# Tower of a fused model: three of the four outer products ahead of the convolution, one PSUM bank per piece of the MLP, and at the tower's end the last sequence's norm ahead of the pair's

## The chip, the cores and the metric

One program runs on all 8 cores of one Trainium2 chip, each on 4 of the 32 sequences, with no exchange between cores. The metric is the device time in microseconds (us) of the slowest core, over the whole program. Before the change it is 235.85 us, the median of 3 runs (235.81 to 236.12).

A core has five engines, each with its own queue that is worked off in order: TensorE (PE in the profile: matmuls and transposes, with its weight loads as PEld), VectorE (DVE), ScalarE (ACT), GpSimd (POOL) and SyncE (SP, which issues the DMAs). They wait for each other on counting semaphores. A matmul writes its result into PSUM, which has 8 banks; VectorE and ScalarE read it from there.

## The reference, cut to what matters

All is fp32. `x` gives the coefficients of a state-space kernel; its output `h` has 32 sequences of 128 positions and width 1024.

```python
h = tok(x)                                  # (32, 128, 1024)
y = layernorm(h) @ Win.T + bin              # to width 128
for layer in range(4):
    z = silu(layernorm(y) * w1 + b1)
    y = y + sconv(z) * scl                  # a causal convolution: one complex pole for each channel
    z = layernorm(y) * w2 + b2
    y = y + silu(z @ W1.T + c1) @ W2.T + c2 # 128 -> 512 -> 128
h = h + layernorm(y) @ Wout.T + bout        # back to width 1024
h = h + experts(layernorm(h))               # a base product, a router, 2 of 8 low-rank experts
```

## The kernel before, in words

The program has three parts: the state-space kernel and the first projection (to about 97 us of the profiled execution), the tower, which is the loop over the layers (97 to 160 us), and the output projection with the experts (160 to 234 us). The change lies in the tower.

A core has 4 sequences (C = 4) and 4 layers (NL = 4), hence 16 units `k`; unit `k` is sequence `k % 4` in layer `k // 4`. Units go through four stages in 19 slots: in slot `t` the first stage works on unit `t`, the second on `t - 1`, the third on `t - 2`, the fourth on `t - 3` (`slots`, and `stage[q]` in each engine's `slot`). The order within a slot is written out by hand, once for each engine. Every sequence keeps its 128 x 128 stream `y` in one PSUM bank (`STREAM` = 2, 3, 6, 7), and results are added there by matmuls that accumulate.

- First stage (unit `t`): norm 1. VectorE takes statistics of the stream (`st`, `mv`), ScalarE adds the epsilon (`ve`), GpSimd raises to the power of -0.5 (`rs`), VectorE normalises (`xn`, w = 0). TensorE transposes it into bank 0 (`turned(k, 0)`), and ScalarE applies weight, bias and SiLU (`act_s`).
- Second stage (unit `t - 1`): the convolution as two scans over the positions. VectorE and GpSimd multiply `act_s` by tables (`uc`, `us`), VectorE scans and multiplies again (`scan_c`, `scan_s`), and TensorE transposes both into the stream (two matmuls against the identity; in the first layer a third one, of `res`, opens the stream's accumulation).
- Third stage (unit `t - 2`): norm 2 in the same way (w = 1), the transpose into bank 1 (`turned(k, 1)`), and ScalarE's weight and bias (`zb`).
- Fourth stage (unit `t - 3`): the MLP. The hidden width of 512 is four pieces of 128 (`FC` = 4). `hidden` makes the four pieces from `zb`; ScalarE applies bias and SiLU to each (`hid`); `outer` multiplies each piece by its part of W2 and adds it to the stream (the four outer products).

The pieces lie two in a bank, pieces 0 and 1 in bank 4 and pieces 2 and 3 in bank 5 (`HIDDEN`), and ScalarE reads a piece only when TensorE is done with both of its bank. TensorE's order in a slot is: four hidden pieces, a matmul for the bias `b2`, outer products 0 and 1, the convolution, `turned` of the third stage, outer products 2 and 3, `turned` of the first stage.

GpSimd has, at the end of each slot from slot 4 on, one subtraction of 128 x 580 numbers (`wbl`, `rest_chunk`), which prepares a split weight for the last part and waits for the second stage's last multiplication.

At the tower's end (slots 16 to 18; `LAST_PAIR0` is 16) the last norm of the first two sequences (the pair, j = 0) begins while the other two are still in the tower: `front_statistics(0)` takes the statistics (`bsf`, `mvf`, `vef`), GpSimd's `front_rstd(0)` the power (`rsf`), `front_norm(0)` normalises (`xz`), `front_turned(0)` transposes, ScalarE makes `zf` and `zh`, VectorE `zl`, and `front_wout(0)` is the first product with Wout. In the kernel before, VectorE does `front_statistics(0)` at the end of slot 16 and `front_norm(0)` in slot 17 ahead of norm 2 of the last unit, and GpSimd does `front_rstd(0)` first in slot 17.

Of the kernel before, what the change touches and what calls it, by code (L numbers as in the profile page):

```python
# [16 lines left out]
P = 128  # L17
BATCH, L = 32, 1024
C = BATCH // CORES
H = 128  # L20
D = 128
NL = 4
FC = 4
# [22 lines left out]
LAST_PAIR0 = (NL - 1) * C + 4  # L46
# [19 lines left out]
HIDDEN = (4, 5)  # L66
# [24 lines left out]
def wait(eng, semaphore, value):  # L91

    if value > 0:
        eng.wait_ge(semaphore, value)
# [33 lines left out]
    return 2 if s == 1 else 0  # L128


def hidden_at(f):

    return HIDDEN[f // 2], f % 2 * P


def normed(stage):
# [5 lines left out]
def build_program(nc, x1, x2, params, vecs_in, bin_in, win_t, w1_t, w2_t, b2_in, wout_t, wcat_t, bbase_in,  # L142
                  lora_b, out):
    with ExitStack() as ctx:
# [211 lines left out]
        def _(pool):  # L356
# [71 lines left out]
            for n in ON_POOL:  # L428
                last = rotation(n)
# [33 lines left out]
            def front_rstd(j):  # L463
                pool.wait_ge(f_ve, j + 1)
                tt(rsf[:, j], vef[:, j], powers[:, 0, 0:2], ALU.pow).then_inc(f_rs, 1)

            def slot(t, stage):
                if t == LAST_PAIR0 + 1:
                    front_rstd(0)
                k = stage[1]  # L470
                if k is not None:
                    c, lay, u = seqs[k]
                    pool.wait_ge(t_s[0], k + 1)
                    wait(pool, t_ss, k - 1)
                    tt(us[:, u], act_s[:, u], sin_t[:, lay], ALU.mult).then_inc(t_us, 1)
                w = normed(stage)
                if w is not None:
                    pool.wait_ge(t_ve, t + 1)
                    tt(rs[:, t % 2, w], ve[:, t % 2, w], powers[:, 0, w], ALU.pow).then_inc(t_rs, 1)
                if t < 3:  # L480
                    pool.wait_ge(t_xn[0], t + 1)
                for i in quarters_in(t):
                    rest(i)
                if t >= 4 and k is not None:

                    pool.wait_ge(t_ms, k + 1)
                for i in chunks_in(t):
                    rest_chunk(i)
# [18 lines left out]
        def _(act):  # L507
# [137 lines left out]
            def slot(t, stage):  # L645
                w = normed(stage)
                if w is not None:
                    for k, w_ in [(stage[q], q // 2) for q in (0, 2) if stage[q] is not None]:
                        act.wait_ge(t_mv[w_], k + 1)

                    wait(act, t_rs, t - 1)
                    a(ve[:, t % 2, w], mv[:, t % 2, w, 1], ACT.Copy, bias=EPS).then_inc(t_ve, 1)
                k = stage[3]
                if k is not None:
                    c, lay, u = seqs[k]
                    wait(act, t_w2, k - 1)
                    for f in range(FC):
                        bank, at = hidden_at(f)

                        act.wait_ge(t_w1, FC * k + f // 2 * 2 + 2)  # L660
                        a(hid[:, u, f], psum[:, bank, at:at + H], ACT.Silu, bias=vec(B1 + lay * FC + f)).then_inc(t_hid, 1)  # L661
                if t == 2:

                    act.wait_ge(w_sum, 2)
                    a(wsum[:, LATE_COLUMNS], psum[:, LATE_BANK, :], ACT.Copy, scale=float(L)).then_inc(w_sums, 1)
                for i in leading_in(t):
                    leading(i)
                k = stage[2]
                if k is not None:
                    c, lay, u = seqs[k]  # L670
                    act.wait_ge(t_tp[1], k + 1)
                    wait(act, t_w1, FC * (k - 1))
                    a(zb[:, u], psum[:, 1, 0:H], ACT.Identity, bias=vec(LN2B + lay),  # L673
                      scale=vec(LN2W + lay)).then_inc(t_s[1], 1)
                k = stage[0]
                if k is not None:
                    c, lay, u = seqs[k]
                    act.wait_ge(t_tp[0], k + 1)
                    wait(act, t_us, k - 1)
                    wait(act, t_uc, k - 1)  # L680
                    a(act_s[:, u], psum[:, 0, 0:H], ACT.Silu, bias=vec(LN1B + lay),  # L681
                      scale=vec(LN1W + lay)).then_inc(t_s[0], 1)
                if t == LAST_PAIR0 + 1:
                    front_z(0)
# [34 lines left out]
        def _(dve):  # L719
# [204 lines left out]
            last = BATCHES - 1  # L924
# [52 lines left out]
            def slot(t, stage):  # L977
                norms = [(stage[q], q // 2) for q in (0, 2) if stage[q] is not None]
                k = stage[1]
                for n in reversed(norms):  # L980

                    if n[1] or t == 0 or t >= C:
                        statistics(*n)
                for n in reversed(norms):
                    aggregate(*n)
                if k is not None:
                    c, lay, u = seqs[k]
                    if k == 0:
                        dve.wait_ge(s_tab, 2)
                    dve.wait_ge(t_s[0], k + 1)  # L990
                    tt(uc[:, u], act_s[:, u], cos_t[:, lay], ALU.mult).then_inc(t_uc, 1)
                if k is not None:
                    modulus = cols[:, 6, lay:lay + 1].broadcast_to([P, H])
                    dve.wait_ge(t_uc, k + 1)

                    wait(dve, t_conv, k - 1)
                    v.tensor_tensor_scan(scan_c[:, u], modulus, uc[:, u], cols[:, 12, lay:lay + 1], ALU.mult,  # L997
                                         ALU.add).then_inc(t_sc, 1)
                if k is not None:
                    dve.wait_ge(t_us, k + 1)  # L1000
                    v.tensor_tensor_scan(scan_s[:, u], modulus, us[:, u], cols[:, 13, lay:lay + 1], ALU.mult,  # L1001
                                         ALU.add).then_inc(t_ss, 1)
                if k is not None:
                    dve.wait_ge(t_sc, k + 1)
                    tt(scan_c[:, u], scan_c[:, u], cos_s[:, lay], ALU.mult).then_inc(t_mc, 1)
                    if k == 0:
                        dve.wait_ge(s_tab, 3)
                    dve.wait_ge(t_ss, k + 1)
                    tt(scan_s[:, u], scan_s[:, u], sin_s[:, lay], ALU.mult).then_inc(t_ms, 1)  # L1009
                for b, c in PIECES_IN.get(t, ()):  # L1010
                    block_residual(b, [c])
                if t == LAST_PAIR0 + 1:
                    front_norm(0)
                for n in reversed(norms):
                    normalise(t, *n)
                if t == LAST_PAIR0 + 2:
                    front_zl(0)
                    front_x0(0, 0)
                    front_xl(0, 0)
                    front_x0(0, 1)  # L1020
                    front_x0(1, 1)
                if t + 1 < C:

                    block_residual(NB - 1, [t + 1])
                    statistics(t + 1, 0)
                if t == LAST_PAIR0:
                    front_statistics(0)


            def front_statistics(j):  # L1030
                dve.wait_ge(t_w2, (NL - 1) * C + 2 * (j + 1))
# [10 lines left out]
            def front_norm(j):  # L1042
                dve.wait_ge(f_rs, j + 1)
                wait(dve, f_tp, j)
                for b in range(2):
                    ins = ts(xz[:, b], psum[:, STREAM[2 * j + b], 0:D], mvf[:, j, b, 0:1], rsf[:, j, b:b + 1], ALU.subtract, ALU.mult)
                ins.then_inc(f_xn, 1)
# [120 lines left out]
        def _(pe):  # L1168
# [130 lines left out]
                wait(pe, t_s[w], k)  # L1299
                nc.tensor.transpose(psum[:, w, 0:H], xn[:, w, u], ident[:]).then_inc(t_tp[w], 1)  # L1300

            def hidden(k):
                c, lay, u = seqs[k]
                pe.wait_ge(t_s[1], k + 1)
                for f in range(FC):
                    bank, at = hidden_at(f)
                    if f % 2 == 0:

                        wait(pe, t_hid, FC * (k - 1) + f + 2 if k else 0)
                    mm(psum[:, bank, at:at + H], w1[:, lay, f * P:(f + 1) * P], zb[:, u], start=True,  # L1310
                       stop=True).then_inc(t_w1, 1)

# [9 lines left out]
            def slot(t, stage):  # L1322
                last, k = stage[3], stage[1]
                if last is not None:
                    hidden(last)
                    c, lay, u = seqs[last]
                    mm(psum[:, STREAM[c], 0:D], ident[:, 0:1].broadcast_to([P, H]), b2[:, lay], start=False, stop=False,
                       skip_group_check=True)
                    if t == LAST_PAIR0 + 2:
                        front_wout(0)  # L1330

                        pe.wait_ge(t_hid, FC * NL * C)
                        front_wout(1)
                    outer(last, (0, 1))
                if k is not None:
                    c, lay, u = seqs[k]
                    if lay == 0:
# [8 lines left out]
                if stage[2] is not None:  # L1346
                    turned(stage[2], 1)
                if last is not None:
                    outer(last, (2, 3))
                if stage[0] is not None:  # L1350
                    turned(stage[0], 0)
                if t < 2:
# [163 lines left out]
```

## Time and profile before

| | |
|---|---|
| median of 3 runs | 235.85 us |
| the profiled execution | 236.22 us |
| its span, slowest core | 234.4 us (cores 233.1 to 234.4) |
| PE busy | 206.2 us, 88% |
| DVE busy | 195.8 us, 84% |
| ACT busy | 133.7 us, 57% |
| POOL busy | 77.2 us, 33% |
| largest line in the chain that ended last | L1386, 7% (products of the experts) |
| L1317, the outer products, in that chain | 3% |

The profile comes from one execution and its slowest core, core 5. The span runs from the first instruction to the last; the time of an execution holds 1.8 us more around it. An fp32 matmul stands as two passes, so that eight rows of one line are four matmuls. A row's duration overlaps with that of the next row on TensorE; the distance of the starts is what one pass takes from the queue. Behind a row stands in brackets how long the engine had been idle before it, and whose work ended that.

### The profile page before, as it was taken

The page shows a single profiled execution, that of the slowest core. Times are in us where ns is not written, and L with a number is a line of the kernel's source. Part 1 is how long each engine was busy: PE and PEld are TensorE (multiplying, and loading weights), DVE is VectorE, ACT ScalarE, POOL GpSimd, SP SyncE. Part 2 cuts the span into 40 slices and gives each one's busy share as a digit, 9 for nine tenths or more (in the row PEclk, how much of TensorE's full clock was granted, in tenths as well). Part 3 has the DMA queues.
Part 4 walks back from the last instruction along what each step waited for, and adds up shares of the span by engine and source line. Part 5 has one row for each costly group of instructions (what it writes and reads, how often), then busy time and mean ns, then how long its engine had stood idle before and what let it go on. Part 6 is the DMA issues. An engine that isn't in the chain of part 4 may idle for free.

```text
span 234.4 us, 4455 instructions; the slowest of 8 cores (233.1 to 234.4 us)
## 1 busy us (share of the span) xinstructions
PE 206.2 (88%) x1566; PEld 177.6 (76%) x1566; DVE 195.8 (84%) x515; ACT 133.7 (57%) x342; POOL 77.2 (33%) x123
## 2 busy tenths in 40 slices
PE   0559995998989899779999999989899999999991
PEld 0534575988989897348888888878799999899890
DVE  4999999999999997898898898863979795776851
ACT  5989997897483847357788878754250210301000
POOL 7850000000000001354878788779140120310400
PEclk9999999799999999999999999999999999999997
DMA  4999991000000000000000000000000300202002
GB/s 105 294 309 335 287 366 43 0 3 0 3 3 0 3 1 4 1 0 0 0 3 1 3 1 0 3 1 0 0 3 0 89 3 0 89 4 89 0 0 89
DMA packets 5861, 12.53 MB, mean 53 GB/s; under 512 B 592, under 2 KB 3536, under 8 KB 5328
## 3 DMA queue, kind: packets, MB, share of 16 engines
q1 hardware_dynamic: 5840, 12.26, 16.9%
q8 instruction: 12, 0.20, 0.3%
q14 instruction: 9, 0.07, 0.1%
HBM read 10.16 MB, written 2.10 MB: 52 GB/s over the span
## 4 chain that ended last, share of the span: by engine, by line
PE 58%; DVE 24%; ACT 5%; DMA 4%; issue 4%; SPq 1%; POOL 1%; POOLq 0%; DVEq 0%; ACTq 0%
PE psum L1386 7%; PE psum L1388 7%; PE psum L1387 7%; PE psum L1179 5%; PE psum L1247 4%; DMA wraw<-wcat_t 4%; PE psum L1248 4%; PE psum L1317 3%; DVE scan_c L997 3%; DVE much_d L312 3%; DVE fine_d L315 3%; PE psum L1343 3%; ACT act_s L681 3%; PE psum L1263 3%; DVE scan_s L1001 2%
## 5 line engine op out<-in xcount | busy, mean ns | idle before, releaser
L1247 PE MATMUL psum<-much_d,fine_d 128*64 128x64 f32 x256 | 32.3, 229 | 2.7 <-DVE much_d L883 2.7
L1386 PE MATMUL psum<-wbh,xh 128*128 128x324 f32 (+1 forms) x96 | 33.4, 348 | 0.9 <-DVE xl L1080 0.9
L1388 PE MATMUL psum<-wbh,xl 128*128 128x324 f32 (+1 forms) x96 | 32.5, 338 | 0.0
L1387 PE MATMUL psum<-wbl,xh 128*128 128x324 f32 (+1 forms) x96 | 32.5, 338 | 0.0
L1248 PE MATMUL psum<-much_d,fine_d 128*64 128x64 f32 x256 | 31.6, 226 | 0.0
L1247 PEld LDWEIGHTS psum<-much_d,fine_d 128*64 128x64 f32 x256 | 26.0, 142 | 4.2 <-DVE much_d L883 3.5
L435 POOL TENSOR_TENSOR rsk<-rsk,powers 128x3 f32<-128x3 f32 (+1 forms) x2 | 1.4, 716 | 79.0 <-DVE rsk L897 79.0
L619 ACT ACTIVATE kt<-psum 64x256 f32<-64x256 f32 (+1 forms) x32 | 18.9, 592 | 14.5 <-PE psum L1248 14.3
L1248 PEld LDWEIGHTS psum<-much_d,fine_d 128*64 128x64 f32 x256 | 26.0, 143 | 0.0
L461 POOL TENSOR_TENSOR wbl<-wraw,wbh 128x580 fp32r<-128x580 f32 x16 | 22.6, 1416 | 5.2 <-DVE scan_s L1009 4.7
L1317 PE MATMUL psum<-w,hid 128*128 128x128 f32 x128 | 21.3, 291 | 0.5 <-ACT hid L661 0.5
L1179 PE MATMUL psum<-wraw,over_l 128*128 128x512 f32 (+1 forms) x48 | 19.1, 547 | 2.6 <-DMA wraw<-wcat_t 2.6
L312 DVE TENSOR_TENSOR much_d<-xw,far_d 128x512 f32<-128x512 f32 x32 | 20.6, 684 | 0.1
L315 DVE TENSOR_TENSOR fine_d<-tab_d 128x512 f32<-128x512 f32 x32 | 20.6, 684 | 0.0
L1386 PEld LDWEIGHTS psum<-wbh,xh 128*128 128x128 f32 x96 | 18.1, 189 | 2.4 <-issue 1.1
L1388 PEld LDWEIGHTS psum<-wbh,xl 128*128 128x128 f32 x96 | 18.0, 188 | 1.4
L661 ACT ACTIVATE hid<-psum,vecs 128x128 f32<-128x128 f32 x64 | 18.2, 369 | 1.5 <-PE psum L1310 0.2
L1387 PEld LDWEIGHTS psum<-wbl,xh 128*128 128x128 f32 x96 | 18.1, 188 | 1.3
L1310 PE MATMUL psum<-zb,w 128*128 128x128 f32 x128 | 18.5, 288 | 0.4 <-ACT zb L673 0.3
L1317 PEld LDWEIGHTS psum<-w,hid 128*128 128x128 f32 x128 | 17.7, 194 | 1.2 <-ACT hid L661 0.7
L1310 PEld LDWEIGHTS psum<-zb,w 128*128 128x128 f32 x128 | 15.5, 191 | 3.9 <-ACT zb L673 3.8
L502 POOL TENSOR_TENSOR rso<-rso,powers 128x1 f32<-128x1 f32 x4 | 2.6, 646 | 39.5 <-DVE rso L1104 39.5
(248 smaller groups left out, 506.8 us busy)
## 6 DMA issues: line engine op xcount, KB each, us to landing
wraw<-wcat_t SPq DMA_DIRECT2D x4, 1160.0 KB, 15.2
w<-w_t SPq DMA_DIRECT2D x2, 1024.0 KB, 23.2
out<-h SPq DMA_DIRECT2D x8, 162.0 KB, 4.2
out<-h SPq DMA_DIRECT2D x4, 188.0 KB, 2.8
winm<-win_t SPq DMA_DIRECT2D x1, 512.0 KB, 6.3
woraw<-wout_t SPq DMA_DIRECT2D x1, 512.0 KB, 13.0
lbraw<-lora_b SPq DMA_DIRECT2D x1, 512.0 KB, 13.3
bbase<-bbase_in SPq DMA_DIRECT2D x1, 512.0 KB, 14.5
```

The lines of the kernel that those rows point to most:

```text
L312: yield tt(dst.rearrange("p h (a c) -> p h a c", c=C), xw[:, part, t, :].unsqueeze(2).broadcast_to(wide_x), far[:, part, :, t].rearrange(" ...
L315: yield tt(dst.rearrange("p h (b a) -> p h b a", a=8), near[:, part, 0, t].unsqueeze(2).broadcast_to(wide_p), near[:, 1 - part, 1, t].unsq ...
L461: tt(wbl[:, k, n], wraw[:, k, n], wbh[:, k, n].bitcast(F32), ALU.subtract).then_inc(w_lo, 1)
L619: ins = a(dst, src, ACT.Copy)
L1179: ins = mm(psum[:, bank, 0:cols_.stop - cols_.start], over_l[:], wraw[:, k, cols_], start=(k == 0), stop=(k == A - 1))
L1247: mm(o, fine_d[:, s % DB, 0, h], much, start=True, stop=False)
L1248: ins = mm(o, fine_d[:, s % DB, 1, h], much, start=False, stop=True)
L1310: mm(psum[:, bank, at:at + H], w1[:, lay, f * P:(f + 1) * P], zb[:, u], start=True, stop=True).then_inc(t_w1, 1)
L1317: ins = mm(psum[:, STREAM[c], 0:D], hid[:, u, f], w2[:, lay, f], start=False, stop=(f == FC - 1), skip_group_check=True)
L1386: mm(dst, xh[:, u, k, :], wbh[:, k, o:o + n], start=(k == 0), stop=False)
L1387: mm(dst, xh[:, u, k, :], wbl[:, k, o:o + n], start=False, stop=False)
L1388: return mm(dst, xl[:, u, k, :], wbh[:, k, o:o + n], start=False, stop=(bank == 4 and k == A - 1))
```

## The change

Three edits, which have no matmul, activation or vector instruction more or less.

TensorE runs outer products 0, 1 and 2 ahead of the convolution, and only the product of piece 3 between the two transposes. Each piece of the MLP lies in a bank of its own: piece 0 in the upper part of bank 1, piece 1 in bank 4, piece 2 in bank 5, piece 3 in the upper part of bank 0 (the last unit keeps the old places). ScalarE then waits for one piece instead of for the bank's two. Piece 3 waits until ScalarE has read the first stage's transpose from bank 0. The waits of `hidden` for `hid` go, since the outer products wait for all of it. At the end, VectorE takes norm 2 of the last unit ahead of the pair's norm, both in the statistics and in the normalising, and GpSimd its power ahead of the pair's.

```diff
-def hidden_at(f):
-
-    return HIDDEN[f // 2], f % 2 * P
+def hidden_at(k, f):
+
+    return ((1, P), (4, 0), (5, 0), (0, P))[f] if k < NL * C - 1 else (HIDDEN[f // 2], f % 2 * P)
...
             def slot(t, stage):
-                if t == LAST_PAIR0 + 1:
-                    front_rstd(0)
...
                     tt(rs[:, t % 2, w], ve[:, t % 2, w], powers[:, 0, w], ALU.pow).then_inc(t_rs, 1)
+                if t == LAST_PAIR0 + 1:
+                    front_rstd(0)
...
-                        bank, at = hidden_at(f)
-
-                        act.wait_ge(t_w1, FC * k + f // 2 * 2 + 2)
+                        bank, at = hidden_at(k, f)
+                        act.wait_ge(t_w1, FC * k + (f + 1 if k < NL * C - 1 else f // 2 * 2 + 2))
...
                 if t == LAST_PAIR0 + 1:
-                    front_norm(0)
+                    front_statistics(0)
                 for n in reversed(norms):
                     normalise(t, *n)
+                if t == LAST_PAIR0 + 1:
+                    front_norm(0)
...
-                if t == LAST_PAIR0:
-                    front_statistics(0)
...
-            def hidden(k):
+            def hidden(t, k):
...
-                    bank, at = hidden_at(f)
-                    if f % 2 == 0:
-
-                        wait(pe, t_hid, FC * (k - 1) + f + 2 if k else 0)
+                    bank, at = hidden_at(k, f)
+                    if bank == 0:
+
+                        pe.wait_ge(t_s[0], min(t, NL * C))
...
-                    hidden(last)
+                    hidden(t, last)
...
-                    outer(last, (0, 1))
+                    outer(last, (0, 1, 2))
...
                 if last is not None:
-                    outer(last, (2, 3))
+                    outer(last, (3,))
```

TensorE's queue in one slot from the middle of the tower, before (`psum<-zb,w` are the hidden pieces, `psum<-w,hid` the outer products, `scan_c` and `scan_s` the convolution, `psum<-ident,xn` the two transposes; t_s2 and t_xn2 belong to norm 2, t_s1 and t_xn1 to norm 1):

```order
L1310 MATMUL psum<-zb,w 128x128 [waits t_hid,t_s2]
L1310 MATMUL psum<-zb,w 128x128
L1310 MATMUL psum<-zb,w 128x128 [waits t_hid]
L1310 MATMUL psum<-zb,w 128x128
L1327 MATMUL psum<-b,ident 128x128
L1317 MATMUL psum<-w,hid 128x128 [waits t_hid] x2
L1343 MATMUL psum<-ident,scan_c 128x128 [waits t_mc]
L1345 MATMUL psum<-ident,scan_s 128x128 [waits t_ms]
L1300 MATMUL psum<-ident,xn 128x128 [waits t_s2,t_xn2]
L1317 MATMUL psum<-w,hid 128x128 [waits t_hid] x2
L1300 MATMUL psum<-ident,xn 128x128 [waits t_s1,t_xn1]
```

And the same slot of the changed kernel, whose lines stand one lower:

```order
L1309 MATMUL psum<-zb,w 128x128 [waits t_s2]
L1309 MATMUL psum<-zb,w 128x128 x2
L1309 MATMUL psum<-zb,w 128x128 [waits t_s1]
L1326 MATMUL psum<-b,ident 128x128
L1316 MATMUL psum<-w,hid 128x128 [waits t_hid] x3
L1342 MATMUL psum<-ident,scan_c 128x128 [waits t_mc]
L1344 MATMUL psum<-ident,scan_s 128x128 [waits t_ms]
L1299 MATMUL psum<-ident,xn 128x128 [waits t_s2,t_xn2]
L1316 MATMUL psum<-w,hid 128x128 [waits t_hid]
L1299 MATMUL psum<-ident,xn 128x128 [waits t_s1,t_xn1]
```

One outer product has moved from the space between the two transposes to the place ahead of the convolution, the hidden pieces have lost their waits for `hid`, and the fourth has a new one for `act_s`.

VectorE's queue at the tower's end, from the last unit's convolution on, before (`bsf`, `mvf`, `vef` are the pair's statistics, `xz` its normalising; `st`, `mv`, `xn` norm 2 of the last unit):

```order
L1009 TENSOR_TENSOR scan_s<-scan_s,sin_s 128x128 [waits t_ss]
L974 TENSOR_SCALAR xn<-psum,mv,rs 128x128 [waits t_tp2,t_rs]
L1033 BN_STATS bsf<-psum 128x6 [waits t_w2]
L1033 BN_STATS bsf<-psum 128x6
L1037 BN_AGGR mvf<-bsf 128x2 [waits f_bn]
L1037 BN_AGGR mvf<-bsf 128x2
L1040 TENSOR_SCALAR vef<-mvf 128x2 [waits f_mv]
L963 BN_STATS st<-psum 128x6 [waits t_conv]
L968 BN_AGGR mv<-st 128x2 [waits t_bn2]
L1046 TENSOR_SCALAR xz<-psum,mvf,rsf 128x128 [waits f_rs]
```

And in the changed kernel:

```order
L1009 TENSOR_TENSOR scan_s<-scan_s,sin_s 128x128 [waits t_ss]
L974 TENSOR_SCALAR xn<-psum,mv,rs 128x128 [waits t_tp2,t_rs]
L963 BN_STATS st<-psum 128x6 [waits t_conv]
L968 BN_AGGR mv<-st 128x2 [waits t_bn2]
L1032 BN_STATS bsf<-psum 128x6 [waits t_w2]
L1032 BN_STATS bsf<-psum 128x6
L1036 BN_AGGR mvf<-bsf 128x2 [waits f_bn]
L1036 BN_AGGR mvf<-bsf 128x2
L1039 TENSOR_SCALAR vef<-mvf 128x2 [waits f_mv]
L974 TENSOR_SCALAR xn<-psum,mv,rs 128x128 [waits t_tp2,t_rs]
```

The last unit's statistics and its `xn` have gone ahead of the pair's `bsf` and `xz`; `xz` comes behind the rows shown.

## Rows read from the trace of the kernel before

**Rows 1.** Windows: tower's middle, last part (us; PE, PEld, DVE, ACT, POOL; clock).

```profile
113.58:151.41 37.83, 37.19 (x265) 32.08 (x265) 33.37 (x122) 30.84 (x88) 30.21 (x34) 1.00 0.01 1
160.21:230.00 69.79, 67.88 (x418) 62.74 (x418) 52.60 (x140) 13.58 (x25) 17.02 (x14) 1.00 0.09 26
```

**Rows 2.** Chain that ended last, one slot (start us, us, what).

```profile
117.02 0.47 ACT act_s L681
...
119.87 0.45 PE psum L1317 x4
120.31 0.12 PE psum L1300
...
120.46 0.47 ACT act_s L681
```

**Rows 3.** Timeline of that slot and the next (start us, us, engine).

```profile
119.24 1.41 POOL L461 TENSOR_TENSOR wbl<-wraw,wbh 128x580 fp32r<-128x580 f32 x1 [0.35 <-DVE scan_s L1009]
...
119.56 0.31 PE L1300 MATMUL psum<-ident,xn 128*128 128x128 f32 x1
...
119.70 0.61 PE L1317 MATMUL psum<-w,hid 128*128 128x128 f32 x4
...
119.91 0.46 ACT L673 ACTIVATE zb<-psum,vecs 128x128 f32<-128x128 f32 x1 [0.41 <-PE psum L1300]
...
120.42 1.16 PE L1310 MATMUL psum<-zb,w 128*128 128x128 f32 x8
...
120.90 0.20 ACT L652 ACTIVATE ve<-mv 128x2 f32<-128x2 f32 x1
120.95 0.29 DVE L991 TENSOR_TENSOR uc<-act_s,turn_t 128x128 f32<-128x128 f32 x1
121.00 0.56 POOL L475 TENSOR_TENSOR us<-act_s,turn_t 128x128 f32<-128x128 f32 x1 [0.35 <-ACT act_s L681]
121.23 1.15 ACT L661 ACTIVATE hid<-psum,vecs 128x128 f32<-128x128 f32 x4
...
121.65 0.75 PE L1317 MATMUL psum<-w,hid 128*128 128x128 f32 x4
...
122.45 0.49 PE L1343 MATMUL psum<-ident,scan_c 128*128 128x128 f32 x2
```

**Rows 4.** Timeline of slot 3, the first with an MLP.

```profile
106.07 0.46 ACT L673 ACTIVATE zb<-psum,vecs 128x128 f32<-128x128 f32 x1 [0.44 <-PE psum L1300]
...
106.42 0.45 ACT L681 ACTIVATE act_s<-psum,vecs 128x128 f32<-128x128 f32 x1
...
107.38 1.12 ACT L661 ACTIVATE hid<-psum,vecs 128x128 f32<-128x128 f32 x4
...
108.36 0.39 PE L1341 MATMUL psum<-res,ident 128*128 128x128 f32 x2
```

**Rows 5.** Timeline of the tower's end, slots 16 to 18.

```profile
153.62 1.41 POOL L461 TENSOR_TENSOR wbl<-wraw,wbh 128x580 fp32r<-128x580 f32 x1 [0.49 <-DVE scan_s L1009]
...
154.74 0.50 DVE L1033 BATCH_NORM_STATS2 bsf<-psum 128x6 f32<-128x128 f32 x2 [0.87 <-PE psum L1317]
...
155.80 0.70 POOL L465 TENSOR_TENSOR rsf<-vef,powers 128x2 f32<-128x2 f32 x1 [0.77 <-DVE vef L1040]
...
156.53 0.73 DVE L1046 TENSOR_SCALAR xz<-psum,mvf,rsf 128x128 f32<-128x128 f32 x2 [0.40 <-POOL rsf L465]
157.18 0.40 DVE L974 TENSOR_SCALAR xn<-psum,mv,rs 128x128 f32<-128x128 f32 x1
...
158.67 0.56 ACT L690 ACTIVATE zf<-psum,vecs 128x256 f32<-128x256 f32 x1 [0.20 <-PE psum L1364]
...
160.21 0.39 PE L1377 MATMUL psum<-zh,woh 128*128 128x256 f32 x1 [0.31 <-DVE zl L1051]
```

**Rows 6.** Timeline of slot 1.

```profile
99.27 0.46 POOL L475 TENSOR_TENSOR us<-act_s,turn_t 128x128 f32<-128x128 f32 x1 [0.21 <-ACT act_s L681]
99.30 0.58 DVE L991 TENSOR_TENSOR uc<-act_s,turn_t 128x128 f32<-128x128 f32 x1
```

## Prediction

> **What bounds the kernel now.** I read the stages first. In the tower's middle the windows show TensorE busy for 37.19 of 37.83 us at the full clock (1.00, the 2.4 GHz level), and VectorE for 33.37 [rows 1]. A reader should not take this for a TensorE bound: the row counts overlapping passes, and the third view shows gaps. In the last part TensorE is busy for 67.88 of 69.79 us; there it is the bound, so that what the tower saves moves that part forward as a whole.
>
> Second the chain of waits. In the tower it is a loop, one turn for each slot: from `act_s` at 117.02 to the next at 120.46, 3.44 us [rows 2]. From `act_s` it runs on VectorE through the scans to the convolution and norm 2, then along TensorE's queue: the transpose of norm 2, four passes of the outer products (0.45 us, so 0.11 a pass), the transpose of norm 1, and `act_s` again.
>
> Third the timeline of a slot [rows 3]. I count from the transpose of norm 2 at 119.56, called 0. The outer products start at 0.14, `zb` at 0.35, the hidden pieces at 0.86, `act_s` at 0.90, `hid` at 1.67, outer products 0 and 1 at 2.09, the convolution at 2.89, and the next transpose of norm 2 at 3.44. `act_s` to that transpose takes 2.54, and it is VectorE's work. The row of products 0 and 1 runs 0.75, its last pass starts 0.28 before its end, at 2.56, and frees the queue at 2.67: 0.22 before the convolution, just the room of one more product.
>
> **The steady slot.** One outer product is two passes, 0.22 us. Taken from between the transposes, it lets the transpose of norm 1 end 0.22 earlier, and `act_s` could begin at 0.68. Then ScalarE is late next: `zb` stands ahead of `act_s` in its queue. In slot 3, where the transposes stand back to back, `act_s` begins 0.35 after `zb` [rows 4]. So `act_s` begins at 0.35 + 0.35 = 0.70 instead of 0.90. The 2.54 behind it have the same instructions in the same order, so I take them as they are: the slot becomes 2.54 + 0.70 = 3.24, which is 0.20 less.
>
> VectorE's statistics for norm 1 wait for the last outer product, which ends 0.22 earlier too, so that VectorE's room before `uc` does not shrink. GpSimd is idle for 0.35 before `us` [rows 3]; 0.15 of it remain. Its `wbl` ends at 120.65, which is 3.63 after `act_s`; the next `uc` would come 3.24 + 0.49 = 3.73 after it, 0.10 later.
>
> **Does the third product fit ahead of the convolution?** Here the banks decide. Today `hid` starts 0.81 after the hidden pieces, since both pieces of bank 4 (four passes) must be there. With a bank for each, two passes do, 0.22 less: 0.86 + 0.59 = 1.45. `ve` is not in the way: it starts 0.44 after `act_s`, at 1.14, and takes 0.20. The four activations take 1.15 and the last 0.37, so they start 0.26 apart, and the third ends at 1.45 + 0.52 + 0.37 = 2.34. Its product frees TensorE some 0.38 later: today the second piece ends at 121.23 + 0.26 + 0.37 = 121.86, and the row of its products starts at 121.65 and runs 0.75 less the last pass's 0.28, so the last pass starts at 122.12 and the next may start 0.11 later, at 122.23 or 0.37 behind the piece. That makes 2.72. The convolution's data are there at 2.89 - 0.20 = 2.69. The 0.03 cost nothing: the convolution's first two passes take 0.49 today against 0.39 for two passes in a stream [rows 3, 4], so that coming straight behind a product gives back 0.10.
>
> The bounds: the trace shows no slot with a bank for each piece. At best `hid` starts behind `ve` at about 1.25, which gains nothing further since ScalarE's 0.70 decides. At worst it starts as today at 1.67; the product then frees TensorE at 2.94, 0.25 late, of which 0.10 come back: the slot is 3.39 and gains 0.05 only. I take 1.45, as the wait removed is read from the code and the passes from rows. The new wait of piece 3 for `act_s` costs nothing: `act_s` ends at 0.70 + 0.46 = 1.16, and piece 3 comes six passes after 0.86, at 1.52. If that cover were gone, the bias matmul and all products behind it would wait. The waits for `hid` taken out of `hidden` were long met.
>
> **The first two slots.** Slots 3 and 4 still hold the matmul of `res` ahead of the convolution, two passes (0.22). In slot 3 `hid` starts at 107.38, the third product would free TensorE 1.27 later at 108.65, `res` at 108.87. Today `res` stands at 108.36 and the convolution follows about 0.3 later: some 0.2 late, less the 0.10. In slot 4 about as much. I take 0.19 for both.
>
> **The sum up to the last `act_s`.** Thirteen slots (3 to 15) have both an MLP and a norm 1: 13 x 0.20 = 2.60, less 0.19: 2.4 us.
>
> **The tower's end** [rows 5], in times of before. Today `bsf` starts at 154.74 when the outer products of unit 13 end, `rsf` follows at 155.80, `xz` runs from 156.53 to 157.26, and `xn` of the last unit stands behind it, to 157.58. The transpose of `xn`, two outer products and only then the transposes of `xz` follow on TensorE, and `zf` starts at 158.67. After the change `st` and `mv` of the last unit go into the 0.87 us that VectorE waits ahead of `bsf`; `bsf` stays where it is, and so do `vef` and, on GpSimd, `rsf`: `rs` for `xn` waits there for `wbl` to end at 155.03 and is done by 155.6, before `rsf` at 155.7. So `xn` runs while GpSimd makes `rsf`, and its transpose and the outer product of piece 3 are through when `xz` ends, now at about 157.2. The transposes of `xz` follow at once: 0.05 to start, 0.11 and 0.28 for two passes, 0.04 to ScalarE: `zf` at 157.65 in place of 158.67, 1.0 us earlier. From `zf` to the first product with Wout (1.54 us, 160.21) nothing has changed. The bound from below is nothing gained, if `xz` is late by as much. That the last unit's MLP begins earlier as well costs nothing, since TensorE waits for `zl` then.
>
> **Total:** 2.4 + 1.0 = 3.4 us. The profiled execution took 236.22 us, its span 234.4; 3.4 less are 232.8 and 231.0. The execution lies 0.37 above the median of 235.85, so for the median I predict 232.4 us.
>
> **Rivals.**
> - The third product makes the convolution late. Two passes early were not what `hid` waited for; it starts at 1.67 and the slot is 3.39. 13 x 0.05 - 0.19 + 1.0 = 1.5: 234.4. For it: my count leaves only 0.1 of room. Against: `hid` follows TensorE's passes, not `ve`.
> - The end pays nothing: `xz` still comes last, behind a `wbl` of GpSimd or behind TensorE's queue. 2.4 alone: 233.4.
> - No change. In slot 1 `us` began 0.03 ahead of `uc`, and `uc` took 0.58 [rows 6]; in the tower `uc` begins 0.05 ahead and takes 0.29 [rows 3]. If the shorter slot turns that order round, or lets `wbl` run into `uc`, each slot gets 0.29 back: 3.53, or 0.09 more than today, and 13 x 0.09 + 0.19 - 1.0 = 0.4 more: 236.2. Against it: VectorE's room ahead of `uc` stays. The Trainium skill, page SBUF — State Buffer, section Who interferes with whom, has the rule behind this: a VectorE instruction with two SBUF inputs and a GpSimd instruction that reads SBUF share a port, and whichever issues first blocks the other for its whole length. The rows of slot 1 agree. By that rule alone a slot could not fall below 3.14, where `wbl` meets `uc`; 3.24 stays above.
> - Slower. Activations on pieces in separate banks no longer overlap, and each takes its whole 0.37; `hid` starts at 1.67. The third product then frees TensorE at 1.67 + 1.11 + 0.37 = 3.15, 0.46 late, less 0.10: the slot is 3.60, 0.16 longer. 13 x 0.16 + 0.19 - 1.0 = 1.3: 237.1. It decides from a convolution 0.36 late. Against it: the step from piece 1 to piece 2 changes the bank today, and the four still take 1.15.
>
> **Chances.** Forecast 0.64, late convolution 0.14, end without gain 0.10, no change 0.06, slower 0.06. A measurement of this kernel tells about 0.2%, 0.47 us. Faster: 0.64 + 0.14 + 0.10 = 0.88. The range reaches from 231.8 (a slot of 3.20 and 1.1 at the end) to 234.5, which takes in the late convolution.
>
> **What the profile will show.** Right: `act_s` every 3.24 us; `act_s` 0.35 behind `zb`; `hid` about 0.59 behind the hidden pieces; three outer products ahead of a convolution that starts with no gap; the transposes of `xz` straight behind `xz`; `zf` to the first product with Wout unchanged; and the last part as long as before. Wrong: slots of 3.39 or more with TensorE waiting for `hid` ahead of the third product, `uc` at 0.5, or a longer last part.

## The result, and the profile after

The changed kernel takes 232.54 us (232.48 to 233.14) against 235.94 us for the kernel before beside it; the ratio is 0.9863, with a 95% interval of 0.9841 to 0.9884. In a later call it was 232.72 us against 236.08 us, 0.9855 (0.9838 to 0.9871). These medians and those below are of undisturbed executions: one of the first four of the changed kernel (296.49 us; the median of all four is 232.84 us) and one each of e2, of e6 and of the later call's kernel before are left out. So the change saves 3.2 to 3.4 us, where 3.4 were forecast.

The traces say where. The table has, for each run, the median over its eight cores of four distances: from the start of the first `act_s` to that of the last (the fifteen slots), on to `zf`, on to the first product with Wout, and on to the last instruction of TensorE; then the three kinds of slot. The labels are those of the experiments below.

| | slots | to `zf` | to Wout | last part | slots 3, 4, later |
|---|---|---|---|---|---|
| before | 52.64 | 7.26 | 1.53 | 69.10 | 3.71, 3.44, 3.44 |
| after | 50.16 | 6.20 | 1.79 | 69.09 | 3.53, 3.38, 3.23 |
| e1: order alone | 51.42 | 6.91 | 1.66 | 69.09 | 3.53, 3.50, 3.34 |
| e2: banks alone | 52.66 | 7.26 | 1.53 | 69.06 | 3.71, 3.44, 3.44 |
| e3: end alone | 52.64 | 6.39 | 1.79 | 69.09 | 3.71, 3.44, 3.44 |
| e4: order and banks | 50.15 | 6.81 | 1.66 | 69.09 | 3.53, 3.38, 3.23 |
| e5: after, one `wbl` later | 50.15 | 6.20 | 1.53 | 69.10 | 3.53, 3.38, 3.23 |
| e6: after, bias first | 50.05 | 6.20 | 1.79 | 69.09 | 3.53, 3.28, 3.23 |
| e7: after, `res` first | 49.99 | 6.20 | 1.79 | 69.09 | 3.51, 3.23, 3.23 |
| e8: after, all three | 49.99 | 6.20 | 1.53 | 69.10 | 3.51, 3.23, 3.23 |

After against before: 2.48 us less in the slots, 1.06 less up to `zf`, 0.26 more from there to Wout, nothing in the last part. That is 3.28 us.

A steady slot of the changed kernel, from its timeline (start, duration, engine, line, operation, in brackets the idle time before and who ended it); it answers to [rows 3]:

```profile
118.89 1.42 POOL L461 TENSOR_TENSOR wbl<-wraw,wbh 128x580 fp32r<-128x580 f32 x1 [0.35 <-DVE scan_s L1009]
...
119.21 0.31 PE L1299 MATMUL psum<-ident,xn 128*128 128x128 f32 x1
...
119.36 0.39 PE L1316 MATMUL psum<-w,hid 128*128 128x128 f32 x2
...
119.56 0.46 ACT L673 ACTIVATE zb<-psum,vecs 128x128 f32<-128x128 f32 x1 [0.43 <-PE psum L1299]
...
119.92 0.45 ACT L681 ACTIVATE act_s<-psum,vecs 128x128 f32<-128x128 f32 x1
...
120.07 1.16 PE L1309 MATMUL psum<-zb,w 128*128 128x128 f32 x8 [0.22 <-ACT zb L673]
...
120.39 0.29 DVE L991 TENSOR_TENSOR uc<-act_s,turn_t 128x128 f32<-128x128 f32 x1
120.44 0.56 POOL L473 TENSOR_TENSOR us<-act_s,turn_t 128x128 f32<-128x128 f32 x1
120.65 1.14 ACT L661 ACTIVATE hid<-psum,vecs 128x128 f32<-128x128 f32 x4
...
121.28 0.83 PE L1316 MATMUL psum<-w,hid 128*128 128x128 f32 x6
...
121.58 0.26 DVE L1005 TENSOR_TENSOR scan_c<-scan_c,cos_s 128x128 f32<-128x128 f32 x1
...
121.95 0.43 PE L1342 MATMUL psum<-ident,scan_c 128*128 128x128 f32 x2
...
122.22 0.39 PE L1344 MATMUL psum<-ident,scan_s 128*128 128x128 f32 x2
...
122.44 0.31 PE L1299 MATMUL psum<-ident,xn 128*128 128x128 f32 x1
```

Count from the transpose of norm 2 at 119.21. `zb` comes at 0.35 as before, but the row of outer products between the transposes has two passes instead of four, and `act_s` follows at 0.71, which is 0.36 behind `zb` (0.55 in [rows 3]). The hidden pieces begin at 0.86, `hid` at 1.44. Three products (six passes) start at 2.07, the convolution stands straight behind them at 2.74, and the next transpose comes at 3.23. The convolution's second half (L1344) starts 0.38 behind the end of VectorE's last multiplication for its first half (121.58 + 0.26 = 121.84, 122.22). In the kernel before it was 0.38 too (122.14 + 0.26 = 122.40, 122.78):

```profile
122.14 0.26 DVE L1005 TENSOR_TENSOR scan_c<-scan_c,cos_s 128x128 f32<-128x128 f32 x1
...
122.78 0.39 PE L1345 MATMUL psum<-ident,scan_s 128*128 128x128 f32 x2
```

So VectorE's data still set the convolution, although its row now starts without a gap.

TensorE's busy time needs care here. Eleven slots of the changed kernel and the last part, by windows (length; then PE, PEld, DVE, ACT, POOL busy, clock, DMA share and GB/s), against [rows 1]:

```profile
113.45:149.00 35.55, 33.17 (x264) 30.89 (x264) 33.33 (x122) 29.44 (x89) 30.03 (x34) 1.00 0.01 2
156.99:226.80 69.81, 67.91 (x418) 62.73 (x418) 52.61 (x140) 13.30 (x24) 17.02 (x14) 1.00 0.09 26
```

The same matmuls at the same granted clock (1.00, the 2.4 GHz level) now keep TensorE busy for 33.17 us where 37.19 were counted. Short waits between passes count as busy: four passes of the outer products take 0.61 us in a stream and 0.75 where they wait for `hid`, both in [rows 3], and the whole row counts. After the change the waits are fewer, and the one for `zb` (0.22) stands open as idle time. So "98% busy" before was no bound of the tower. VectorE's 33.3 us did not move. The last part keeps its length.

The tower's end, from the timeline, against [rows 5]:

```profile
152.16 0.46 DVE L1032 BATCH_NORM_STATS2 bsf<-psum 128x6 f32<-128x128 f32 x2
...
153.19 0.70 POOL L465 TENSOR_TENSOR rsf<-vef,powers 128x2 f32<-128x2 f32 x1
...
153.87 2.79 POOL L461 TENSOR_TENSOR wbl<-wraw,wbh 128x580 fp32r<-128x580 f32 x2
153.93 0.73 DVE L1045 TENSOR_SCALAR xz<-psum,mvf,rsf 128x128 f32<-128x128 f32 x2 [0.34 <-POOL rsf L465]
...
154.71 0.44 PE L1363 MATMUL psum<-ident,xz 128*128 128x128 f32 x2
...
155.19 0.56 ACT L690 ACTIVATE zf<-psum,vecs 128x256 f32<-128x256 f32 x1
155.65 0.56 ACT L690 ACTIVATE zh<-psum,vecs 128x256 fp32r<-128x256 f32 x1
...
156.24 0.69 DVE L1050 TENSOR_TENSOR zl<-zf,zh 128x256 fp32r<-128x256 f32 x1 [1.58 <-ACT zh L690]
156.99 0.19 PEld L1376 LDWEIGHTS psum<-zh,woh 128*128 128x128 f32 x1 [0.70 <-DVE zl L1050]
```

The transposes of `xz` begin 0.05 behind its end (153.93 + 0.73 = 154.66), and `zf` comes 1.26 behind the start of `xz`; in [rows 5] it was 2.14. But `zl` takes 0.69. In the kernel before it took 0.43:

```profile
156.98 2.79 POOL L461 TENSOR_TENSOR wbl<-wraw,wbh 128x580 fp32r<-128x580 f32 x2
...
159.72 0.43 DVE L1051 TENSOR_TENSOR zl<-zf,zh 128x256 fp32r<-128x256 f32 x1 [2.15 <-ACT zh L690]
```

Before, `zl` began 0.05 ahead of the end of GpSimd's two `wbl` (156.98 + 2.79 = 159.77). After, it begins 0.42 ahead of it (156.66), and its end (156.93) lies 0.27 behind theirs.

### The profile page after: what moved, and what is told of

Read it like the earlier page. It is cut to its first block, busy times and chain, and to the rows that moved or that the text cites. A ratio compares the mean times of both kernels' runs of the same rounds, so it can differ in the third digit from the quotient of the medians.

```text
span 231.4 us, 4440 instructions; the slowest of 8 cores (230.4 to 231.4 us)
## 1 busy us (share of the span) xinstructions
PE 201.3 (87%) x1566; PEld 175.9 (76%) x1566; DVE 196.1 (85%) x515; ACT 132.1 (57%) x342; POOL 77.3 (33%) x123
## 4 chain that ended last, share of the span: by engine, by line
PE 52%; DVE 32%; ACT 7%; issue 6%; DMA 1%; POOL 1%; DVEq 0%; POOLq 0%; ACTq 0%
PE psum L1309 8%; PE psum L1385 7%; PE psum L1387 7%; PE psum L1386 7%; DVE much_d L312 5%; DVE fine_d L315 5%; PE psum L1316 5%; ACT zb L673 3%; PE psum L1246 3%; PE psum L1262 3%; PE psum L1247 2%; DVE res L904 2%; DVE far_d L852 2%; PE psum L1342 2%; DVE much_d L883 2%
## 5 line engine op out<-in xcount | busy, mean ns | idle before, releaser
L1316 PE MATMUL psum<-w,hid 128*128 128x128 f32 x128 | 19.5, 276 | 0.0
L1316 PEld LDWEIGHTS psum<-w,hid 128*128 128x128 f32 x128 | 17.2, 194 | 0.0
```

Of the source, the lines that this page charges most:

```text
L1316: ins = mm(psum[:, STREAM[c], 0:D], hid[:, u, f], w2[:, lay, f], start=False, stop=(f == FC - 1), skip_group_check=True)
```

## The experiments

The first four take the change apart, on the kernel before.

**e1_order_only.** Three products ahead of the convolution, pieces still two in a bank.

```diff
-                    outer(last, (0, 1))
+                    outer(last, (0, 1, 2))
...
-                    outer(last, (2, 3))
+                    outer(last, (3,))
```

> The kernel before with one edit alone: outer products 0, 1 and 2 ahead of the convolution, pieces still two in a bank, tower's end as before. Theory (ScalarE starts hid only when both pieces of bank 4 are there, 0.81 us after the hidden pieces, so the third product frees TensorE at 2.94 after norm 2's transpose and the convolution comes 0.25 late, 0.10 of it given back): act_s every 3.39 us instead of 3.44, TensorE idle ahead of the third product, about 0.5 us faster in all (235.4). Rival (the banks matter nothing, the order alone gives the gain): act_s every 3.24, about 2.4 us faster (233.5).

Measured: 234.69 us against 236.09, ratio 0.9941 (0.9924 to 0.9958); the slot is 3.34, 0.10 less, where 3.39 were expected. Its timeline:

```profile
119.39 0.27 PE L1300 MATMUL psum<-ident,xn 128*128 128x128 f32 x1
...
119.70 0.46 ACT L673 ACTIVATE zb<-psum,vecs 128x128 f32<-128x128 f32 x1 [0.31 <-PE psum L1300]
...
120.06 0.45 ACT L681 ACTIVATE act_s<-psum,vecs 128x128 f32<-128x128 f32 x1
...
121.02 1.14 ACT L661 ACTIVATE hid<-psum,vecs 128x128 f32<-128x128 f32 x4 [0.34 <-PE psum L1310]
...
121.44 1.00 PE L1317 MATMUL psum<-w,hid 128*128 128x128 f32 x6
...
122.28 0.39 PE L1343 MATMUL psum<-ident,scan_c 128*128 128x128 f32 x2
```

`act_s` comes early, as in the changed kernel, but `hid` waits 0.34 for the second piece of its bank and starts 0.81 behind the hidden pieces (120.21). TensorE then waits for the third piece: its six passes take 1.00, and the convolution comes 2.89 behind the transpose instead of 2.74. This is the late convolution of the first rival: its second half starts 0.52 behind the end of `scan_c` (121.98 to 122.50) instead of 0.38. It gains 0.10 and not the 0.05 of its price, as 0.04 of the lateness comes back: `xn` has been ready for longer here, the row of the transpose takes 0.27 instead of 0.31, and `zb` starts 0.31 behind the transpose instead of 0.35.

**e2_banks_only.** A bank for each piece, order as before.

```diff
-def hidden_at(f):
+def hidden_at(k, f):
 
-    return HIDDEN[f // 2], f % 2 * P
+    return ((1, P), (4, 0), (5, 0), (0, P))[f] if k < NL * C - 1 else (HIDDEN[f // 2], f % 2 * P)
...
-                        act.wait_ge(t_w1, FC * k + f // 2 * 2 + 2)
+                        act.wait_ge(t_w1, FC * k + (f + 1 if k < NL * C - 1 else f // 2 * 2 + 2))
```

> The other half of the tower's change alone: a bank for each piece and the wait for one piece, two outer products on either side of the convolution as before, tower's end as before. Theory: hid starts about 0.6 us after the hidden pieces instead of 0.81, but nothing on the loop waits for it, since the transpose of norm 1 still stands behind two products: act_s every 3.44, time as before (235.9, within 0.3). Rival (the earlier hid is what shortens the slot): act_s every 3.24 to 3.35, 1 to 2.4 us faster.

Measured: 235.94 us, ratio 0.9994 (0.9984 to 1.0003); the slot stays at 3.44. `hid` does start 0.59 behind the pieces, but nothing on the loop waits for it while only two products stand ahead of the convolution:

```profile
120.37 1.16 PE L1309 MATMUL psum<-zb,w 128*128 128x128 f32 x8
...
120.96 1.13 ACT L661 ACTIVATE hid<-psum,vecs 128x128 f32<-128x128 f32 x4
...
122.40 0.49 PE L1342 MATMUL psum<-ident,scan_c 128*128 128x128 f32 x2 [0.21 <-DVE scan_c L1005]
```

The banks alone give 0, the order alone 0.10, and both 0.21 a slot (e4): the banks are worth 0.11 only where the third product needs them.

**e3_end_only.** The three moves at the tower's end alone: `front_rstd(0)` behind the power of slot 17, `front_statistics(0)` from the end of slot 16 to slot 17, `front_norm(0)` behind `normalise`.

```diff
                 if t == LAST_PAIR0 + 1:
-                    front_norm(0)
+                    front_statistics(0)
                 for n in reversed(norms):
                     normalise(t, *n)
+                if t == LAST_PAIR0 + 1:
+                    front_norm(0)
...
```

> The kernel before with the change of the tower's end alone. Theory: act_s every 3.44; from the last act_s to zf 6.2 us instead of 7.26; from zf to the first product with Wout 1.80 instead of 1.54, because zl now meets GpSimd's two wbl and takes 0.69 instead of 0.43: 0.8 us faster (235.1). Rival (the 0.26 come from the shorter slots ahead of it): 1.54 from zf to the product, 1.05 us faster (234.9).

Measured: 235.32 us, ratio 0.9974 (0.9961 to 0.9986). `zf` comes 0.87 earlier, not the 1.06 expected, and `zl` gives 0.26 of it back:

```profile
156.56 2.79 POOL L461 TENSOR_TENSOR wbl<-wraw,wbh 128x580 fp32r<-128x580 f32 x2
...
158.94 0.69 DVE L1050 TENSOR_TENSOR zl<-zf,zh 128x256 fp32r<-128x256 f32 x1 [1.58 <-ACT zh L690]
```

**e4_tower_only.** e1 and e2 together, without the end.

```diff
-                    outer(last, (0, 1))
+                    outer(last, (0, 1, 2))
...
-    return HIDDEN[f // 2], f % 2 * P
+    return ((1, P), (4, 0), (5, 0), (0, P))[f] if k < NL * C - 1 else (HIDDEN[f // 2], f % 2 * P)
...
```

> The changed kernel with the tower's end as it was before: order of the products and banks, no change at the end. Theory: act_s every 3.23, last act_s to zf 7.26 and zf to the first product 1.54 as before: 2.5 us faster than before (233.4). Together with the end alone this makes the whole change. Rival (the parts overlap): 3.2 us faster, the end then giving nothing.

Measured: 233.13 us, ratio 0.9880 (0.9863 to 0.9896). The slots give 2.49. The stretch up to `zf`, expected unchanged, is 0.45 shorter as well. Half of it comes since one product less stands ahead of the transposes of `xz` (0.22). The other half comes since `bsf`, which waits for the product of unit 13 between the transposes, starts 3.10 behind the last `act_s` instead of 3.33. The first half gives nothing more where `xz` comes last, as in e3, so that e3's 0.87 and this 0.45 together give 1.06 and not 1.32. `zl` is late here too:

```profile
154.16 2.78 POOL L461 TENSOR_TENSOR wbl<-wraw,wbh 128x580 fp32r<-128x580 f32 x2
...
156.67 0.54 DVE L1050 TENSOR_TENSOR zl<-zf,zh 128x256 fp32r<-128x256 f32 x1 [1.92 <-ACT zh L690]
```

In three kernels `zl` starts at three distances ahead of the end of `wbl` (0.41 in e3, 0.27 in e4, 0.42 in after) and always ends 0.27 to 0.28 behind it. The next run tests that by taking the second `wbl` away.

**e5_one_wbl_later.** The changed kernel, with one of the two `wbl` of slot 17 moved behind `zl`.

```diff
-    return {LAST_PAIR0 + 1: [13, 14]}.get(t, [t - 4] if 4 <= t <= LAST_PAIR0 else [])
+    return {LAST_PAIR0 + 1: [13]}.get(t, [t - 4] if 4 <= t <= LAST_PAIR0 else [])
...
-            rest_chunk(15)
+            for i in (14, 15):
+                rest_chunk(i)
```

> The changed kernel, with the second of GpSimd's two wbl of slot 17 moved behind zl (two are then done there one after the other). Theory (zl, a VectorE instruction with two inputs in SBUF, cannot end while GpSimd's wbl is reading SBUF; in the changed kernel the second wbl ends at 156.66 and zl at 156.93): zl takes 0.43 instead of 0.69, from zf to the first product with Wout 1.53 instead of 1.79, 0.26 us faster than the changed kernel; the wbl are still done before the experts' products. Rival (zl is slow since zh comes late or for a reason of its own): 1.79 stays.

Measured: 232.72 us, ratio 0.9846 (0.9827 to 0.9865). `zl` is back at 0.43, and `zf` to the first product with Wout at 1.53:

```profile
153.93 1.41 POOL L461 TENSOR_TENSOR wbl<-wraw,wbh 128x580 fp32r<-128x580 f32 x1
...
156.31 0.43 DVE L1051 TENSOR_TENSOR zl<-zf,zh 128x256 fp32r<-128x256 f32 x1 [1.58 <-ACT zh L691]
...
156.82 2.82 POOL L461 TENSOR_TENSOR wbl<-wraw,wbh 128x580 fp32r<-128x580 f32 x2 [1.48 <-DVE zl L1051]
```

The two `wbl` that follow cost nothing behind it: the last part takes 69.10.

**e6_bias_first.** The changed kernel, with the bias matmul (two passes) ahead of the hidden pieces, where TensorE waits for `zb`. If TensorE's queue set the slot, it would be shorter by these passes.

```diff
-                    hidden(t, last)
                     c, lay, u = seqs[last]
                     mm(psum[:, STREAM[c], 0:D], ident[:, 0:1].broadcast_to([P, H]), b2[:, lay], start=False, stop=False,
                        skip_group_check=True)
+                    hidden(t, last)
```

> The changed kernel with the matmul of the MLP's bias (two passes, 0.22 us) moved ahead of the hidden pieces, into the 0.21 us in which TensorE waits for zb. Theory (the slot is set by the loop of act_s, VectorE's scans, norm 2, zb and act_s, and by hid for the third product; TensorE's own queue is only just covered): act_s every 3.20 to 3.23, at most 0.4 us faster than the changed kernel. Rival (TensorE's queue is the bound now, as the chain of waits of the changed kernel shows it through the hidden pieces, the bias and the outer products): act_s every 3.02, about 2.5 us faster than the changed kernel.

Measured: 232.91 us, ratio 0.9846 (0.9829 to 0.9862). The steady slot stays at 3.23, though the first row of the convolution starts 0.07 behind the end of `scan_c` here (0.11 in the changed kernel). Its second half keeps the 0.38 (121.97 to 122.35):

```profile
121.71 0.26 DVE L1005 TENSOR_TENSOR scan_c<-scan_c,cos_s 128x128 f32<-128x128 f32 x1
...
122.04 0.47 PE L1342 MATMUL psum<-ident,scan_c 128*128 128x128 f32 x2
...
122.35 0.39 PE L1344 MATMUL psum<-ident,scan_s 128*128 128x128 f32 x2
```

So TensorE's queue does not set the steady slot, although the chain that the profile of the changed kernel follows runs along TensorE and `zb` there. Only slot 4 gains, 0.10.

**e7_res_first.** The changed kernel, with the matmul of `res` at the start of its slot instead of ahead of the convolution.

```diff
                 last, k = stage[3], stage[1]
+                if k is not None and seqs[k][1] == 0:
+                    c = seqs[k][0]
+                    pe.wait_ge(s_res, FREED[c])
+                    wait(pe, w_sums, 2 if STREAM[c] == LATE_BANK else 0)
+                    mm(psum[:, STREAM[c], 0:D], ident[:], res[:, c], start=True, stop=False, skip_group_check=True)
...
```

> The changed kernel with the matmul of res (slots 1 to 4) moved to the start of its slot, ahead of the hidden pieces. Theory (in slots 3 and 4 this matmul stands between the third product and the convolution and makes it late): slot 4 falls from 3.38 to about 3.23 and slot 3 from 3.53 by 0.1 to 0.2, 0.2 to 0.35 us faster than the changed kernel. Rival (slots 3 and 4 are long because of VectorE's pieces of res): no change in both.

Measured: 233.01 us, ratio 0.9862 (0.9842 to 0.9882). Slot 4 falls from 3.38 to 3.23, slot 3 only from 3.53 to 3.51, where 0.1 to 0.2 were expected. Slot 3 has another bound, which its timeline shows:

```profile
105.81 0.36 DVE L904 SCALAR_TENSOR_TENSOR res<-psum,rsk,binb 32x128 f32<-32x128 f32 x1
...
106.30 0.45 ACT L681 ACTIVATE act_s<-psum,vecs 128x128 f32<-128x128 f32 x1
...
106.83 0.46 POOL L473 TENSOR_TENSOR us<-act_s,turn_t 128x128 f32<-128x128 f32 x1 [0.25 <-ACT act_s L681]
...
107.03 0.41 DVE L991 TENSOR_TENSOR uc<-act_s,turn_t 128x128 f32<-128x128 f32 x1
...
108.57 0.49 PE L1342 MATMUL psum<-ident,scan_c 128*128 128x128 f32 x2
```

VectorE has a piece of `res` and its statistics to do and comes to `uc` 0.73 behind `act_s` (0.47 in the steady slot). By then `us` is ahead, and `uc` takes 0.41 instead of 0.29. The convolution waits for that. The change did not bring this about. In slot 3 of the kernel before, where `act_s` starts at 106.42 [rows 4], it was the same:

```profile
106.95 0.46 POOL L475 TENSOR_TENSOR us<-act_s,turn_t 128x128 f32<-128x128 f32 x1 [0.25 <-ACT act_s L681]
...
107.15 0.41 DVE L991 TENSOR_TENSOR uc<-act_s,turn_t 128x128 f32<-128x128 f32 x1
```

So the run's rival, VectorE's pieces of `res`, holds for the length of slot 3, and the theory for slot 4. The 0.17 us of this run do not stand out in its total.

**e8_three_moves** (the moves of e5, e6 and e7 together), and once more beside the changed kernel on one chip:

> The changed kernel with all three moves (one wbl later, the bias first, res first). Theory: the sum of the three, 0.5 to 0.9 us faster than the changed kernel, 232.0 to 232.4 in all. Rival (one of them takes back what another gives, as they share the wait for zb): no more than the best of the three alone.

> The changed kernel once more, beside the one with the three moves and on the same chip. Both theories: 0.986 of the kernel before, slots of 3.23, and 1.79 us from zf to the first product with Wout.

> The three moves once more. Theory (what the trace of the slots and of the tower's end gives up reaches the kernel's end): 0.4 us below the changed kernel in this call, or 0.2%, with slot 4 at 3.23 and 1.53 us from zf to the first product with Wout. Rival (the spread of the last part, from the last instruction of TensorE to the end, covers it): the two medians lie within 0.2 us of each other, though the trace shows both gains.

Measured: 232.53 us, ratio 0.9837 (0.9823 to 0.9851). In the direct comparison the changed kernel has 232.72 us (232.58 to 232.95) and the three moves 232.33 us (232.19 to 232.48): 0.39 us apart, with no overlap of the two. The trace of the first run showed 0.43 (0.17 in the slots, 0.26 at `zl`). So both gains reach the end, the rival that the last part covers them falls, and the version with the three moves is the fastest of all. The expected sum of the three, 0.5 to 0.9 us, was too high: bias and `res` together give no more than `res` alone.

## Why the prediction held, and where it did not

**The steady slot** was forecast at 3.24 and is 3.23. Its steps came out as counted: `act_s` 0.36 behind `zb` (0.35 forecast), `hid` at 1.44 (1.45), no change in `uc`. The convolution starts straight behind the products at 2.74 (2.72 forecast), and its second half keeps the 0.38 behind the end of `scan_c`, so the third product does fit. That 1.45 needs the banks is shown by e1, and that the banks are worth nothing by themselves by e2.

**Slots 3 and 4** were to gain 0.21 together (2 x 0.20 - 0.19) and gained 0.23, but 0.18 and 0.06 where about 0.10 each was forecast; that the sum came out is partly luck. The matmul of `res` takes 0.15 from slot 4 and only 0.02 from slot 3 (e7 gives both back). No step named why slot 3 loses so little: VectorE's `uc` is late there in both kernels, so the convolution's data come later and leave the queue more room.

**The tower's end to `zf`** was forecast at 1.0 and is 1.06, from two causes of which the prediction had one. The order at the end alone gives 0.87 (e3). The other 0.19 came where the prediction has "`bsf` stays where it is": with one product less between the transposes, `bsf` starts 3.16 behind the last `act_s` instead of 3.33. So the order was priced 0.13 too high and this not at all, and that 1.06 lies so near to 1.0 is luck.

**The step that failed** is "From `zf` to the first product with Wout (1.54 us, 160.21) nothing has changed". It is 1.79. The instructions on that path are the same, and the prediction looked no further than the path. But `zf` moved 1.06 forward against the last `act_s`, while GpSimd's pair of `wbl`, which runs in the same stretch, moved by less: its end lay 1.10 behind the start of `zf` before (158.67 to 159.77) and lies 1.47 behind it after (155.19 to 156.66). `zl` starts 1.05 behind `zf` in both, and so it now falls well inside `wbl`. The prediction weighed just this conflict at `uc`, where it did not come (`wbl` ends at 120.31, `uc` starts at 120.39, 0.08 apart against 0.10 forecast), and did not look for it at `zl`. Its own rows held the answer: with `rs` and `rsf` done at about 156.5, the pair of `wbl` would have ended near 159.3, behind a `zl` that its own `zf` put at 158.7.

The Trainium skill, page SBUF — State Buffer, section Who interferes with whom, says that a VectorE instruction with both inputs in SBUF and a GpSimd instruction that reads SBUF contend, and that the later one waits until the first is finished. The runs agree at `zl`: 0.43 without an overlap (e5), 0.54 with 0.27 of overlap, 0.69 with 0.41 or 0.42, and in these an end 0.27 to 0.28 behind that of `wbl`. An overlap of 0.05, in the kernel before, cost nothing.

**The sum:** 2.4 + 1.0 were forecast; 2.48 + 1.06 - 0.26 = 3.28 came. The profiled execution went from 236.22 to 233.14 us, 3.08. Between the slowest cores of the two, 0.12 of the remaining 0.20 lie ahead of the first `act_s` and 0.08 behind TensorE's last instruction. These stretches took 98.5 to 99.1 us and 3.9 to 5.5 us on the cores of these runs, whichever the kernel, and belong to no step. The median came 0.14 us above the forecast of 232.4.

**The rivals.** The late convolution is real but needs the pieces two in a bank (e1), where it leaves 0.10 of the gain and not the 0.05 of the prediction. The end without gain falls with e3. The order of `us` and `uc` turned round in no slot: `us` is ahead in slots 1 and 3 in both kernels, and `uc` in all others. That activations on separate banks no longer overlap falls with four `hid` in 1.14 us, against 1.15 in [rows 3].

**What stays open** is what would shorten the slot below 3.23. It is not TensorE's queue (e6). What remains of the loop is VectorE's part from `act_s` to the convolution and ScalarE's `zb` ahead of `act_s`; neither was cut in a run.

## What to carry to other kernels

When a chain is moved forward, look at what the engines beside it do at its new time, not only at its own instructions: here 0.26 of 1.06 us were lost to a GpSimd operation that is on no path, and moving that one operation gave them back. A move that frees a queue and a buffer that feeds it earlier can each be worth little or nothing alone (0.10 and 0 a slot) and 0.21 together, so test them together. And a TensorE that is 98% busy in a window is no bound until the waits inside its rows have been looked at: the same matmuls were later counted at 4 us less.

## What the runs showed of the hardware

A blocked VectorE instruction does not show as idle time. `zl` starts at its usual distance of 0.59 behind the start of `zh` and its row is just longer and ends 0.27 us behind the end of GpSimd's operation. As it takes 0.43 alone, I estimate that about 0.16 of it had gone by ahead of the block. `uc` behaves alike: in slots 1 [rows 6] and 3 it ends 0.15 behind the end of `us`, which is 0.14 less than the 0.29 that it takes alone. The reverse shows as well: `us` on GpSimd takes 0.56 where `uc` begins 0.05 ahead of it, and 0.46 where it comes first and `uc` is the one that grows. So the mean duration of a line over the whole program hides such a conflict; one instruction that is longer than its like is the sign to look for.
